# Reordering a VectorE slot and splitting one output projection in the mixer of a one-layer language model tower

## The chip, the cores and the metric

The kernel runs as one program on one core of a Trainium2 chip. The metric is the device time of one execution, in microseconds; the median of several runs counts.

## The reference, cut to what matters

The input is 4 x 512 token ids. An embedding row is looked up (with a sparse trained correction), then a Mamba-like mixer is added, then a ternary-weight feed-forward layer. The change is inside the mixer:

```python
xn = rms(layernorm(h));  z, xc, B, C, dt = split(xn @ in_proj_w.T)    # 3072 channels of z and of xc
xc = silu(conv_b + sum(conv_w[:, k] * shifted(xc, k) for k in range(4)))
h_t = exp(A*dt_t) * h_(t-1) + B_t x_t ;  y_t = C_t h_t + D x_t       # 48 heads of 64, state 128
y = rms(y) * silu(z) * inner_norm_w ;  out = y @ out_proj_w.T          # 3072 -> 512
```

## The kernel before

The mixer walks 12 groups of 4 heads (256 channels, two channel tiles), and within a group 16 slots, one for each tile of 128 tokens (4 sequences of 4 chunks). The loop over groups is a hardware loop for groups 1 to 10, and groups 0 and 11 are written out. `body(g, s)` exists once for every engine, and gives that engine's instructions of slot `s`, in order; each engine runs its own list in order, and the engines meet only at semaphores. All orders are written out by hand.

Products in float32 are made from two halves: `hi` is the rounded value, `lo` the rest, and three matmul passes (hi by hi, hi by lo, lo by hi) are added in one PSUM bank. `split_products` issues the passes; a pass can have a wait before it.

On TensorE a slot holds: `p_d` of the next slot (L722, one matmul, the slot's first), one input projection `p_proj` for a later sequence (L738, 12 matmuls; slots with s % 4 of 0 and 1 make x, those of 2 and 3 make z), the output projection `p_o` of the token tile of slot s-2 (L746 or L749, 6 matmuls), `p_y` (8 small matmuls, L769 and L771), in slots with s % 4 of 2 and 3 the transposes `p_xt` (L779), and in slots with s % 4 below 3 the state product `p_s` (L785). `p_proj` has two banks, and a slot's projection waits until VectorE has finished with the one of two slots before (L731, L733). `p_o` has one bank: it waits for VectorE's addition of the slot before (L740, `acc_done`). `p_xt` waits for VectorE's L953.

On VectorE a slot holds, in this order: `gate` = y * z (L938), `g_lo` = gate - g_hi (L943, which waits for ScalarE's rounding `g_hi`, L840, itself waiting for `gate`), in slot 2 the two low halves of the output weights `wo_lo` (L891), in slots with s % 4 of 2 and 3 the last step of silu (L953), then either three taps of the convolution and a short fix-up (L966, L970; s % 4 of 1 and 2) or the last step of z's silu (L975; s % 4 of 0 and 3), the product `m_t` (L983), in some slots further weight halves or a piece of the ternary weights (L987, L989), `acc` (L994: adds the finished `p_o` to the sum), `y` (L1002), `c_dec` for the next slot (L1011), and `h_next` (L1018, s % 4 below 3), the recurrent state that the next slot's `p_y` needs.

ScalarE makes the exponentials, `x_dec`, `g_hi`, `sq`, `e_last` (which `m_t` waits for) and the high halves; those of the output weights, `wo_hi` (L801), stand at the end of its slot 1. GpSimd adds the squares `y_acc` in even slots (L1039) and makes `h_dec` (L1056) after `h_next`. SP's queue issues every transfer of the mixer.

In slot 2 the three passes of `p_o` are already ordered so that the one with `wo_lo` comes last:

```python
last = split_products(p_o[:, :], (y_hi, w_hi, rounded), (y_lo, w_hi, rest),
                      (y_hi, w_lo, (w_lo_done, 6, g, 6)))
```

Of the kernel before, what the change touches and what calls it, by code (L numbers as in the profile page):

```python
# [32 lines left out]
ALU = mybir.AluOpType  # L33
# [16 lines left out]
SLOTS = BATCH * CHUNKS  # L50
# [443 lines left out]
def mixer(nc, d, k):  # L494
# [4 lines left out]
    with ExitStack() as ctx:  # L499
# [33 lines left out]
        gate = sb("gate", [P, GT, P])  # L533
# [11 lines left out]
        p_o = bank("p_o", [P, DIM])  # L545
# [34 lines left out]
        def exists(g, slot):  # L580

            return not isinstance(g, int) or 0 <= g * SLOTS + slot < GROUPS * SLOTS
# [121 lines left out]

        @block.tensor
        def _(pe):
            def split_products(out, *passes):


                for p, (w, x, before) in enumerate(passes):  # L710
                    if before is not None:
                        wait(pe, *before)
                    for c in range(len(w)):
                        last = pe.matmul(out, w[c], x[c], start=(p == 0 and c == 0),  # L714
                                         stop=(p == len(passes) - 1 and c == len(w) - 1))
                return last

            def body(g, s):
# [20 lines left out]
                if exists(g, s - 2):  # L739
                    wait(pe, acc_done, 16, g, s - 2)  # L740
                    y_hi, y_lo = ([y_part[:, s % 2, c, :] for c in range(GT)] for y_part in (g_hi, g_lo))
                    w_hi, w_lo = ([w[:, c, :] for c in range(GT)] for w in (wo_hi, wo_lo))
                    rounded, rest = (ghi_done, 16, g, s - 1), (glo_done, 16, g, s - 1)
                    if s == 2:
                        wait(pe, w_hi_done, 6, g, 6)
                        last = split_products(p_o[:, :], (y_hi, w_hi, rounded), (y_lo, w_hi, rest),  # L746
                                              (y_hi, w_lo, (w_lo_done, 6, g, 6)))
                    else:
                        last = split_products(p_o[:, :], (y_hi, w_hi, rounded), (y_hi, w_lo, None),  # L749
                                              (y_lo, w_hi, rest))  # L750
                    last.then_inc(o_done, 1)
                i, q = s // CHUNKS, s % CHUNKS
                if exists(g, s):
                    wait(pe, y_done, 16, g, s - 1)
# [27 lines left out]
                if q < CHUNKS - 1 and exists(g, s):  # L782
                    wait(pe, xdec_done, 12, g, state_count(i, q))
                    wait(pe, h_done, 12, g, state_count(i, q) - 1)
                    pe.matmul(p_s[:, 0:GC], k["b_tok"][:, s % SLOTS, :],  # L785
                              x_dec[:, :, :].rearrange("p h c -> p (h c)"), start=True, stop=True
                              ).then_inc(s_done, 1)
            groups(pe, body)

        @block.scalar  # L790
# [95 lines left out]
        def _(dve):  # L886
# [37 lines left out]
                                  ).then_inc(piece_done, 1)  # L924


            def body(g, s):
                if s == -4:
                    parameters(0)
# [3 lines left out]
                if exists(g, s - 1):  # L933
# [3 lines left out]
                    wait(dve, z_done, 8, g, x_count(i, GT - 1))  # L937
                    dve.tensor_tensor(gate[:, :, :], y[:, :, :],  # L938
                                      z2[:, i % 2, :, q * P:(q + 1) * P], ALU.mult).then_inc(gate_done, 1)
                if exists(g, s - 1):  # L940
                    wait(dve, ghi_done, 16, g, s)
                    wait(dve, o_done, 16, g, s - 3)
                    dve.tensor_tensor(g_lo[:, (s - 1) % 2, :, :], gate[:, :, :], g_hi[:, (s - 1) % 2, :, :],  # L943
                                      ALU.subtract).then_inc(glo_done, 1)

                if s == 2:
                    for n in range(2):
                        weight_lo(g, n)

                i, j, is_x = kind(s)  # L950
                if j in (2, 3) and exists(g, s + 2):
                    wait(dve, xth_done, 8, g, x_count(i, j - 2))
# [4 lines left out]
                if s > -4 and exists(g, s + 3):  # L957
                    if is_x:
                        n = x_count(i, j)
                        wait(dve, par_done, PAR, g, PAR * (i // BATCH) + PAR)  # L960
                        wait(dve, tap_done, 8, g, n)
                        cv = conv[:, i % 2, j, :]
                        for tap in (2, 1, 0):
                            back = TAPS - 1 - tap
                            wait(dve, conv_done, 8 * TAP_OPS, g, TAP_OPS * (n - 1) + back - 1)
                            dve.scalar_tensor_tensor(out=cv[:, back:], in0=p_proj[j % 2][:, 0:SEQ - back],  # L966
                                                     scalar=half[:, 6 * j + tap:6 * j + tap + 1], in1=cv[:, back:],
                                                     op0=ALU.mult, op1=ALU.add).then_inc(conv_done, 1)
                        wait(dve, conv_done, 8 * TAP_OPS, g, TAP_OPS * n - 1)
                        dve.tensor_tensor(cv[:, 0:TAPS - 1], cv[:, 0:TAPS - 1], head_in[:, j, :], ALU.add  # L970
                                          ).then_inc(conv_done, 1)
                    else:
                        n = x_count(i, j - GT)
                        wait(dve, zth_done, 8, g, n)
                        dve.scalar_tensor_tensor(out=z2[:, i % 2, j - GT, :], in0=z2[:, i % 2, j - GT, :], scalar=1.0,  # L975
                                                 in1=p_proj[j % 2][:, :], op0=ALU.add, op1=ALU.mult
                                                 ).then_inc(z_done, 1)
                if exists(g, s + 1):

                    wait(dve, e_done, 16, g, s + 2)  # L980
                    wait(dve, elast_done, 16, g, s + 2)
                    m_now = m_t[:, (s + 1) % 2, :, :]
                    dve.tensor_tensor(m_now, m_now,  # L983
                                      k["cb"][:, (s + 1) % SLOTS, :].unsqueeze(1).to_broadcast([P, GH, P]), ALU.mult
                                      ).then_inc(m_done, 1)
# [2 lines left out]
                if s in PIECE_SLOTS:  # L988
                    round_piece(g, PIECE_SLOTS.index(s))  # L989
                i, q = s // CHUNKS, s % CHUNKS  # L990
                if exists(g, s - 2):
                    wait(dve, o_done, 16, g, s - 1)
                    t = (s - 2) % SLOTS
                    dve.tensor_tensor(k["acc"][:, t, :], k["acc"][:, t, :], p_o[:, :], ALU.add  # L994
                                      ).then_inc(acc_done, 1)
                if exists(g, s):
                    wait(dve, y_mm, 16, g, s + 1)
                    wait(dve, x_done, 8, g, x_count(i, GT - 1))
# [15 lines left out]
                if exists(g, s):  # L1014
                    if q < CHUNKS - 1:
                        wait(dve, s_done, 12, g, state_count(i, q))
                        wait(dve, hdec_done, 12, g, state_count(i, q))
                        dve.tensor_tensor(h_next[:, :, :], h_dec[:, :, :],  # L1018
                                          p_s[:, 0:GC].rearrange("p (h c) -> p h c", h=GH), ALU.add
                                          ).then_inc(h_done, 1)  # L1020
                if s == 15 and exists(g, SLOTS):

                    tables(g + 1)
# [595 lines left out]
```

## Time and profile before

| what | us |
|---|---|
| median of 3 runs | 1697.71 (1693.85 to 1702.05) |
| the profiled execution | 1701.68 |
| its span | 1699.9 |
| TensorE busy in the span | 1507.9 |
| VectorE busy in the span | 1380.3 |

The profile describes one execution; its rows add up to its own span. The mixer's slots run from about 165 to 1438 us. The length of a matmul contains the time in which it drains beside the next one, so cadence is read from one start to the next. A time in brackets behind an instruction is how long its engine stood idle before it, and what ended that.

### The profile page before, as it was taken

The page shows a single profiled execution, that of the slowest core. Times are in us where ns is not written, and L with a number is a line of the kernel's source. Part 1 is how long each engine was busy: PE and PEld are TensorE (multiplying, and loading weights), DVE is VectorE, ACT ScalarE, POOL GpSimd, SP SyncE. Part 2 cuts the span into 40 slices and gives each one's busy share as a digit, 9 for nine tenths or more (in the row PEclk, how much of TensorE's full clock was granted, in tenths as well). Part 3 has the DMA queues.
Part 4 walks back from the last instruction along what each step waited for, and adds up shares of the span by engine and source line. Part 5 has one row for each costly group of instructions (what it writes and reads, how often), then busy time and mean ns, then how long its engine had stood idle before and what let it go on. Part 6 is the DMA issues. An engine that isn't in the chain of part 4 may idle for free. (4 is left out here: it accounts for less than half of the span.)

```text
span 1699.9 us, 33969 instructions
## 1 busy us (share of the span) xinstructions
PE 1507.9 (89%) x8882; PEld 1089.5 (64%) x8882; DVE 1380.3 (81%) x2956; ACT 1042.7 (61%) x2312; POOL 427.6 (25%) x441
## 2 busy tenths in 40 slices
PE   4467999999999999999999999999999997189998
PEld 1256777777767777677776777767777775044443
DVE  5844888888888888888888888888888885888886
ACT  3633666666666666576665766656656563178786
POOL 4330221222212222122221222212222121054452
PEclk9989999999999999999999999999999998599999
DMA  9612222221222222222222221222212212600000
GB/s 295 216 39 75 65 76 72 72 86 60 73 70 73 86 60 76 75 66 85 60 78 73 67 84 60 79 73 64 86 60 74 78 49 79 253 7 19 19 25 32
DMA packets 74936, 133.50 MB, mean 79 GB/s; under 512 B 11780, under 2 KB 23694, under 8 KB 72920
## 3 DMA queue, kind: packets, MB, share of 16 engines
q1 hardware_dynamic: 73512, 127.93, 23.4%
q0 software_dynamic: 1280, 4.20, 0.9%
q14 instruction: 120, 0.98, 0.2%
q8 instruction: 24, 0.39, 0.1%
HBM read 116.22 MB, written 15.86 MB: 78 GB/s over the span
## 5 line engine op out<-in xcount | busy, mean ns | idle before, releaser
L714 PE MATMUL p_proj<-x_hi,wi_hi 128*128 128x512 f32 x768 | 218.1, 406 | 23.6 <-DVE conv L970 13.5
L966 DVE SCALAR_TENSOR_TENSOR conv<-p_proj,half,conv 128x511 f32<-128x511 f32 (+2 forms) x288 | 214.9, 746 | 7.5 <-ACT conv L858 0.7
L714 PE MATMUL p_proj<-x_lo,wi_hi 128*128 128x512 f32 x768 | 211.8, 398 | 0.0
L714 PE MATMUL p_proj<-x_hi,wi_lo 128*128 128x512 f32 x768 | 211.0, 396 | 0.0
L1039 POOL TENSOR_TENSOR y_acc<-y_acc,sq 128x256 f32<-128x256 f32 x192 | 179.3, 934 | 101.6 <-ACT sq L843 94.1
L943 DVE TENSOR_TENSOR g_lo<-gate,g_hi 128x256 fp32r<-128x256 f32 x192 | 81.7, 426 | 145.8 <-ACT g_hi L840 145.8
L714 PEld LDWEIGHTS p_proj<-x_hi,wi_hi 128*128 128x128 f32 x768 | 139.7, 190 | 75.3 <-DVE conv L970 34.3
L873 ACT ACTIVATE th_x<-conv 128x512 f32<-128x512 f32 x96 | 60.7, 632 | 206.2 <-DVE conv L970 206.1
L1056 POOL TENSOR_TENSOR h_dec<-h_next,e_row 128x256 f32<-128x256 f32 x96 | 69.8, 727 | 404.7 <-DVE h_next L1018 404.7
L1056 POOL TENSOR_TENSOR h_dec<-h_first,e_row 128x256 f32<-128x256 f32 x48 | 31.8, 662 | 543.9 <-DVE c_dec L1011 543.9
L824 ACT ACTIVATE m_t<-p_d 128x512 f32<-128x512 f32 x192 | 114.0, 594 | 88.3 <-PE p_d L722 66.8
L714 PEld LDWEIGHTS p_proj<-x_lo,wi_hi 128*128 128x128 f32 x768 | 145.0, 189 | 35.6
L714 PEld LDWEIGHTS p_proj<-x_hi,wi_lo 128*128 128x128 f32 x768 | 144.8, 189 | 34.9
L771 PE MATMUL p_y<-m_t,x_tok 128*64 128x128 f32 x1536 | 152.1, 277 | 0.0
L834 ACT ACTIVATE x_dec<-x_tok,e_last 128x64 f32<-128x64 f32 x576 | 151.3, 334 | 0.0
L714 PE MATMUL p_o<-wo_lo,g_hi 128*128 128x512 f32 x384 | 122.9, 401 | 27.6 <-DVE wo_lo L891 27.6
L1011 DVE TENSOR_TENSOR c_dec<-e_row,c_t 128x512 f32<-128x512 f32 x192 | 131.1, 683 | 11.9 <-DMA e_row<-ecum_scratch 11.9
L840 ACT ACTIVATE g_hi<-gate 128x256 fp32r<-128x256 f32 x192 | 79.2, 413 | 98.6 <-DVE gate L938 97.6
L983 DVE TENSOR_TENSOR m_t<-m_t,cb 128x512 f32<-128x512 f32 x192 | 133.2, 693 | 3.3 <-ACT e_last L847 2.7
L1224 PE MATMUL p_w<-tern,q_t 128*128 128x512 bf16 x512 | 121.3, 387 | 15.1 <-DVE ff_h L1452 11.2
L994 DVE TENSOR_TENSOR acc<-acc,p_o 128x512 f32<-128x512 f32 x192 | 130.2, 678 | 5.2 <-PE p_o L714 5.0
L1329 POOL TENSOR_TENSOR u<-ff_h,g 128x512 f32<-128x512 f32 x64 | 95.6, 1504 | 152.2 <-DVE ff_h L1452 151.8
(187 smaller groups left out, 3184.7 us busy)
## 6 DMA issues: line engine op xcount, KB each, us to landing
e_row<-ecum_scratch SPq DMA_DIRECT2D x192, 256.0 KB, 3.3
w_raw<-in_w_ffn SPq DMA_DIRECT2D x12, 1024.0 KB, 8.1
stage<-in_w_in SPq DMA_DIRECT2D x48, 256.0 KB, 3.5
stage<-in_w_ffn SPq DMA_DIRECT2D x48, 256.0 KB, 3.6
cols<-cum_scratch SPq DMA_DIRECT2D x384, 2.0 KB
stage<-in_w_out SPq DMA_DIRECT2D x24, 256.0 KB, 2.8
tern_scratch<-piece SPq DMA_DIRECT2D x48, 128.0 KB, 1.8
tern<-tern_scratch SPq DMA_DIRECT2D x12, 512.0 KB, 5.8
```

The costliest lines, as they stand in the source:

```text
L714: last = pe.matmul(out, w[c], x[c], start=(p == 0 and c == 0), stop=(p == len(passes) - 1 and c == len(w) - 1))
L771: last = pe.matmul(to, x_tok[:, i % 2, q, h * HEAD:(h + 1) * HEAD], m_t[:, s % 2, h, :], start=False, stop=True)
L824: act.activation(m_t[:, (s + 1) % 2, :, :], p_d[:, :, :], ACT.Relu, scale=-1.0).then_inc(relu_done, 1)
L834: ins = act.activation(x_dec[:, h, :], x_tok[:, i % 2, q, h * HEAD:(h + 1) * HEAD], ACT.Identity, scale=e_last[:, s % 2, h:h + 1])
L966: dve.scalar_tensor_tensor(out=cv[:, back:], in0=p_proj[j % 2][:, 0:SEQ - back], scalar=half[:, 6 * j + tap:6 * j + tap + 1], in1=cv[:, ba ...
L983: dve.tensor_tensor(m_now, m_now, k["cb"][:, (s + 1) % SLOTS, :].unsqueeze(1).to_broadcast([P, GH, P]), ALU.mult).then_inc(m_done, 1)
L994: dve.tensor_tensor(k["acc"][:, t, :], k["acc"][:, t, :], p_o[:, :], ALU.add).then_inc(acc_done, 1)
L1011: dve.tensor_tensor(c_dec[:, :, :], e_row[:, :, :], k["c_t"][:, at].unsqueeze(1).to_broadcast([P, GH, P]), ALU.mult).then_inc(cdec_done, 1)
L1039: pool.tensor_tensor(k["y_acc"][:, at], k["y_acc"][:, at], sq[:, j, :, :].rearrange("p n t -> p (n t)"), ALU.add).then_inc(sqa_done, 1)
L1056: pool.tensor_tensor(h_dec[:, :, :], state[:, :, :], e_row[:, :, P - 1:P].to_broadcast([P, GH, HEAD]), ALU.mult).then_inc(hdec_done, 1)
L1224: last = pe.matmul(p[n % 2][:, :], q_t[:, t[1] % 2, w * KT + c, :], tern[:, w, at:at + DIM], start=(c == 0), stop=(c == KT - 1))
L1329: pool.tensor_tensor(u3[:, t[1] % 2, at], h[:, t[1] % 2, at], g3[:, at], ALU.mult).then_inc(u3_ready, 1)
```

## The change

VectorE: `g_lo` moves behind the taps (or behind z's step) and before `m_t`, in every slot. The two `wo_lo` of slot 2 move to slot 1: one between `acc` and `y`, the other behind `h_next`. In slot 2 alone `acc` moves from before `y` to behind `h_next`. TensorE: in slot 2 the first two passes of `p_o` stay, and the third, with `wo_lo`, is issued as the last work of the slot, behind `p_s`; the bank stays open in between.

```diff
--- before.py
+++ after.py
@@ -704,15 +704,15 @@
 
         @block.tensor
         def _(pe):
-            def split_products(out, *passes):
+            def split_products(out, *passes, begun=False, more=False):
 
 
                 for p, (w, x, before) in enumerate(passes):
                     if before is not None:
                         wait(pe, *before)
                     for c in range(len(w)):
-                        last = pe.matmul(out, w[c], x[c], start=(p == 0 and c == 0),
-                                         stop=(p == len(passes) - 1 and c == len(w) - 1))
+                        last = pe.matmul(out, w[c], x[c], start=(p == 0 and c == 0 and not begun),
+                                         stop=(p == len(passes) - 1 and c == len(w) - 1 and not more))
                 return last
 
             def body(g, s):
@@ -743,12 +743,10 @@
                     rounded, rest = (ghi_done, 16, g, s - 1), (glo_done, 16, g, s - 1)
                     if s == 2:
                         wait(pe, w_hi_done, 6, g, 6)
-                        last = split_products(p_o[:, :], (y_hi, w_hi, rounded), (y_lo, w_hi, rest),
-                                              (y_hi, w_lo, (w_lo_done, 6, g, 6)))
+                        split_products(p_o[:, :], (y_hi, w_hi, rounded), (y_lo, w_hi, rest), more=True)
                     else:
-                        last = split_products(p_o[:, :], (y_hi, w_hi, rounded), (y_hi, w_lo, None),
-                                              (y_lo, w_hi, rest))
-                    last.then_inc(o_done, 1)
+                        split_products(p_o[:, :], (y_hi, w_hi, rounded), (y_hi, w_lo, None),
+                                       (y_lo, w_hi, rest)).then_inc(o_done, 1)
                 i, q = s // CHUNKS, s % CHUNKS
                 if exists(g, s):
                     wait(pe, y_done, 16, g, s - 1)
@@ -785,6 +783,8 @@
                     pe.matmul(p_s[:, 0:GC], k["b_tok"][:, s % SLOTS, :],
                               x_dec[:, :, :].rearrange("p h c -> p (h c)"), start=True, stop=True
                               ).then_inc(s_done, 1)
+                if s == 2:
+                    split_products(p_o[:, :], (y_hi, w_lo, (w_lo_done, 6, g, 6)), begun=True).then_inc(o_done, 1)
             groups(pe, body)
 
         @block.scalar
@@ -924,6 +924,11 @@
                                   ).then_inc(piece_done, 1)
 
 
+            def add_output(g, s):
+                wait(dve, o_done, 16, g, s - 1)
+                t = (s - 2) % SLOTS
+                dve.tensor_tensor(k["acc"][:, t, :], k["acc"][:, t, :], p_o[:, :], ALU.add).then_inc(acc_done, 1)
+
             def body(g, s):
                 if s == -4:
                     parameters(0)
@@ -937,16 +942,6 @@
                     wait(dve, z_done, 8, g, x_count(i, GT - 1))
                     dve.tensor_tensor(gate[:, :, :], y[:, :, :],
                                       z2[:, i % 2, :, q * P:(q + 1) * P], ALU.mult).then_inc(gate_done, 1)
-                if exists(g, s - 1):
-                    wait(dve, ghi_done, 16, g, s)
-                    wait(dve, o_done, 16, g, s - 3)
-                    dve.tensor_tensor(g_lo[:, (s - 1) % 2, :, :], gate[:, :, :], g_hi[:, (s - 1) % 2, :, :],
-                                      ALU.subtract).then_inc(glo_done, 1)
-
-                if s == 2:
-                    for n in range(2):
-                        weight_lo(g, n)
-
                 i, j, is_x = kind(s)
                 if j in (2, 3) and exists(g, s + 2):
                     wait(dve, xth_done, 8, g, x_count(i, j - 2))
@@ -975,6 +970,11 @@
                         dve.scalar_tensor_tensor(out=z2[:, i % 2, j - GT, :], in0=z2[:, i % 2, j - GT, :], scalar=1.0,
                                                  in1=p_proj[j % 2][:, :], op0=ALU.add, op1=ALU.mult
                                                  ).then_inc(z_done, 1)
+                if exists(g, s - 1):
+                    wait(dve, ghi_done, 16, g, s)
+                    wait(dve, o_done, 16, g, s - 3)
+                    dve.tensor_tensor(g_lo[:, (s - 1) % 2, :, :], gate[:, :, :], g_hi[:, (s - 1) % 2, :, :],
+                                      ALU.subtract).then_inc(glo_done, 1)
                 if exists(g, s + 1):
 
                     wait(dve, e_done, 16, g, s + 2)
@@ -988,11 +988,10 @@
                 if s in PIECE_SLOTS:
                     round_piece(g, PIECE_SLOTS.index(s))
                 i, q = s // CHUNKS, s % CHUNKS
-                if exists(g, s - 2):
-                    wait(dve, o_done, 16, g, s - 1)
-                    t = (s - 2) % SLOTS
-                    dve.tensor_tensor(k["acc"][:, t, :], k["acc"][:, t, :], p_o[:, :], ALU.add
-                                      ).then_inc(acc_done, 1)
+                if exists(g, s - 2) and s != 2:
+                    add_output(g, s)
+                if s == 1:
+                    weight_lo(g, 0)
                 if exists(g, s):
                     wait(dve, y_mm, 16, g, s + 1)
                     wait(dve, x_done, 8, g, x_count(i, GT - 1))
@@ -1018,6 +1017,10 @@
                         dve.tensor_tensor(h_next[:, :, :], h_dec[:, :, :],
                                           p_s[:, 0:GC].rearrange("p (h c) -> p h c", h=GH), ALU.add
                                           ).then_inc(h_done, 1)
+                if s == 1:
+                    weight_lo(g, 1)
+                if s == 2:
+                    add_output(g, s)
                 if s == 15 and exists(g, SLOTS):
 
                     tables(g + 1)
```

## Rows read from the trace of the kernel before

**Rows 1.** Part 1 of the page: engines, busy us, share, instructions.
```profile
PE 1507.9 (89%) x8882; PEld 1089.5 (64%) x8882; DVE 1380.3 (81%) x2956; ACT 1042.7 (61%) x2312; POOL 427.6 (25%) x441
```

**Rows 2.** Part 5 of the page: busy, mean ns, idle before, what ended it.
```profile
L943 DVE TENSOR_TENSOR g_lo<-gate,g_hi 128x256 fp32r<-128x256 f32 x192 | 81.7, 426 | 145.8 <-ACT g_hi L840 145.8
...
L714 PE MATMUL p_o<-wo_lo,g_hi 128*128 128x512 f32 x384 | 122.9, 401 | 27.6 <-DVE wo_lo L891 27.6
```

**Rows 3.** Timeline of TensorE: start us, length us, instruction. Mostly the slots' first matmul.
```profile
178.08 0.58 PE L722 MATMUL p_d<-rows,cols 128*128 128x512 f32 x1
...
276.51 0.58 PE L722 MATMUL p_d<-rows,cols 128*128 128x512 f32 x1
...
722.58 0.48 PE L722 MATMUL p_d<-rows,cols 128*128 128x512 f32 x1
...
728.54 0.58 PE L722 MATMUL p_d<-rows,cols 128*128 128x512 f32 x1
728.96 1.09 PE L714 MATMUL p_proj<-x_hi,wi_hi 128*128 128x512 f32 x4
...
740.33 0.66 PE L779 MATMUL p_xt<-ident_f,conv 128*128 128x128 f32 x4
...
741.07 0.58 PE L722 MATMUL p_d<-rows,cols 128*128 128x512 f32 x1
...
822.90 0.58 PE L722 MATMUL p_d<-rows,cols 128*128 128x512 f32 x1
...
829.02 0.48 PE L722 MATMUL p_d<-rows,cols 128*128 128x512 f32 x1
...
1337.94 0.58 PE L722 MATMUL p_d<-rows,cols 128*128 128x512 f32 x1
...
1403.69 0.58 PE L722 MATMUL p_d<-rows,cols 128*128 128x512 f32 x1
```

**Rows 4.** Timeline of TensorE, slots 1, 2 and 11 of one group; waits in brackets.
```profile
699.96 0.58 PE L722 MATMUL p_d<-rows,cols 128*128 128x512 f32 x1
...
713.74 0.73 PE L714 MATMUL p_o<-wo_lo,g_hi 128*128 128x512 f32 x2 [2.41 <-DVE wo_lo L891]
...
767.11 1.20 PE L714 MATMUL p_proj<-x_hi,wi_hi 128*128 128x512 f32 x4 [0.58 <-DVE conv L970]
```

**Rows 5.** Timeline of VectorE, slot 2 of the same group.
```profile
710.93 0.43 DVE L943 TENSOR_TENSOR g_lo<-gate,g_hi 128x256 fp32r<-128x256 f32 x1 [0.56 <-ACT g_hi L840]
711.27 2.41 DVE L891 SCALAR_TENSOR_TENSOR wo_lo<-stage,half,wo_hi 128x512 fp32r<-128x512 f32 x2
713.60 0.68 DVE L953 SCALAR_TENSOR_TENSOR conv<-th_x,conv 128x512 f32<-128x512 f32 x1
714.21 2.30 DVE L966 SCALAR_TENSOR_TENSOR conv<-p_proj,half,conv 128x511 f32<-128x511 f32 x3
...
716.71 0.69 DVE L983 TENSOR_TENSOR m_t<-m_t,cb 128x512 f32<-128x512 f32 x1
...
717.92 0.60 DVE L1002 SCALAR_TENSOR_TENSOR y<-conv,d_chan,p_y 128x128 f32<-128x128 f32 x2
...
719.04 0.41 DVE L1018 TENSOR_TENSOR h_next<-h_dec,p_s 128x256 f32<-128x256 f32 x1
719.37 0.42 DVE L938 TENSOR_TENSOR gate<-y,z 128x256 f32<-128x256 f32 x1
```

**Rows 6.** Timeline of ScalarE, slots 0 and 1 of the same group.
```profile
699.94 0.19 ACT L847 ACTIVATE e_last<-m_t 128x4 f32<-128x4 f32 x1
...
705.48 1.33 ACT L801 ACTIVATE wo_hi<-stage,half 128x512 fp32r<-128x512 f32 x2
```

**Rows 7.** Timeline of GpSimd, slot 2 of the same group.
```profile
711.28 1.85 POOL L1039 TENSOR_TENSOR y_acc<-y_acc,sq 128x256 f32<-128x256 f32 x2 [0.43 <-ACT sq L843]
```

**Rows 8.** Groups of VectorE instructions over the whole run, shapes apart.
```profile
L1349 DVE SCALAR_TENSOR_TENSOR acc<-acc,ff_r,ff_resid 128x512 f32<-128x512 f32 x16 | 11.8, 740 | 1.2 <-DMA ff_resid<-resid_scratch 1.0
```

**Rows 9.** Windows: length, busy us (count) by engine, PEclk, DMA share, GB/s.
```profile
290.00:292.00 2.00, 2.00 (x18) 1.67 (x17) 1.90 (x4) 0.00 (x0) 0.00 (x0) 0.50 0.13 38
```

## Prediction

> **What bounds the kernel now.** First I read the busy shares [rows 1]: TensorE at 89% leads, VectorE has 81%, and both have little air inside the mixer. Then the costliest groups with their idle time [rows 2]: TensorE stands 27.6 us before the p_o pass that needs wo_lo, and VectorE stands 145.8 us before g_lo, 192 times. VectorE's idle time matters only where TensorE later waits for VectorE, so the third view is TensorE's timeline, cut at p_d, the first matmul of each slot.
>
> Slots that wait for nothing last 5.96 (s % 4 = 0, 722.58 to 728.54), 12.53 for the next two together (728.54 to 741.07) and 6.12 (the last of four, 822.90 to 829.02) [rows 3]. Four of them make 24.61, a group of 16 slots 98.44 us. The real period is (1337.94 - 276.51) / 10 = 106.14, so 7.70 us of a group are stall, 77.0 in ten groups. Group 0 from its slot 2 (178.08) to 276.51 took 98.43, against 98.44 less one slot of about 6.08, which is 92.36: 6.1 more. Group 11 from slot 1 to slot 11 (1337.94 to 1403.69) took 65.75 against 61.75 (12.53 + 6.12 + 24.61 + 18.49): 4.0 more. All stalls of the mixer together: 87.1 us, 5% of the run. That is what the change can win.
>
> Where they are: slots 1 to 3 of one group last 722.58 - 699.96 = 22.62 against 18.65, so 3.97 of the 7.70, of which 2.41 is the wait for wo_lo. Most of the rest is of one kind: a projection that waits for the taps of the slot before (0.58 in slot 11) [rows 3, 4].
>
> **VectorE's new order.** From starts in slot 2 [rows 5]: g_lo 0.34 (gate has its shape, so 0.34 too), wo_lo pair 2.33, L953 0.61, taps with fix-up 2.50, m_t and acc 1.21, y and c_dec 1.12, h_next 0.33. Before g_lo the engine stands 0.56 here, 0.76 in the mean (145.8 / 192) [rows 2]. The change takes g_lo and this wait from between gate and the taps: 0.9 to 1.1 us earlier in every slot with taps. Nothing is lost behind them, since the taps take 2.50 and ScalarE has g_hi ready after some 0.5. Who waits for the later g_lo is TensorE's lo pass of the next slot, which lies a whole projection further back: I cost it at nothing. In slots with z's step the cover is about 0.6, so a remainder of the wait stays, but there VectorE has air: its slot without extras is 3.95 (gate, g_lo, z's step at the 0.61 of L953, m_t and acc, y and c_dec, h_next) or 4.23 (a further 0.61, no h_next) against TensorE's 5.96 and 6.12. In slots 8 to 11, where VectorE also makes weight halves, its lag adds up over the slots, and so does what the change takes off it: three waits of some 0.56 and one g_lo, 2.0 us at slot 11's L953. The 3.7 us of stall outside slots 1 to 3 (7.70 - 3.97) are waits of 0.6 and less apart, and I take them as gone but for 0.3 us a group: walking slots 8 to 11 with these lengths leaves slot 11 an air that I estimate at only 0.1 to 0.3.
>
> **Slots 1 to 3, step by step** (0 is the start of TensorE's slot 1, 699.96 in the group shown). In slot 1 m_t can start when e_last ends, 699.94 + 0.19, with its signal +0.23 [rows 6]. Then m_t, acc, y, c_dec, h_next, gate of the usual lengths: 0.23 + 1.21 + 1.12 + 0.33 + 0.34 = 3.23; taps to 5.73; g_lo 6.07; m_t and acc 7.28. Here the first wo_lo comes. Its operand wo_hi is ready at 706.14 or before, +6.2 [rows 6], so it doesn't wait. What does it cost? In the trace 1.17 each, always beside GpSimd's y_acc (711.28, two operations of 0.93) [rows 5, 7]. The nearest row without GpSimd is the same kind of instruction, column scalar and two SBUF inputs of 128x512, L1349, 740 ns [rows 8], 0.66 from start to start. In slot 1 there is no y_acc at that time. Bounds 0.66 and 1.17; I take 0.66. The Trainium skill (SBUF — State Buffer, Who interferes with whom) says that a VectorE instruction with two SBUF inputs and a GpSimd instruction that reads SBUF exclude each other, for the whole instruction. By that rule the slow 1.17 is the contention and goes away; it also says that moved two-input work such as g_lo could meet y_acc elsewhere, which in slots with taps it doesn't, for y_acc then runs beside the taps, whose one input is in PSUM.
>
> So wo_lo to 7.94, y and c_dec 9.06, h_next 9.39, second wo_lo 10.05, gate 10.39, L953 11.00 (result at 11.07), taps 13.50. TensorE: slot 2 starts at 6.08; its p_y comes near 10.3 and needs h_next (written 9.5): no wait, 0.8 of air. Its p_xt stands 0.74 before the end of a slot [rows 3], and now also before the moved pass (0.47), so at 12.53 - 0.74 - 0.47 = 11.32 against 11.07: no wait, 0.2 of air. The pass at the slot's end finds wo_lo long ready. Slot 3's projection would start at 12.53 + 0.42 = 12.95 (p_d to p_proj as at 728.96) but needs the taps, 13.50 + 0.05: 0.60 of stall. Then p_o of slot 3 needs acc, which in slot 2 now stands behind h_next: 13.50 + 0.34 + 0.61 + 1.12 + 0.33 + 0.68 = 16.6, against a projection of three passes that ends at 16.4 or 16.5: 0.15 to 0.2. With 0.15 for restarting, slots 1 to 3 keep 0.95 of their 3.97. With wo_lo at 1.17 each (1.0 more) p_xt would wait 0.8 and the taps 0.2 more: 1.95. No DMA is added or moved; SP's loads of the weight pieces wait for wo_lo and come earlier.
>
> **The sum.** 1701.7 (profiled execution; span 1699.9) - 87.1 + 12 x 0.95 (11.4) + 12 x 0.3 (3.6) = 1629.6. The median of before is 4 us under its profiled execution. Part of that is TensorE's clock: behind the wait for wo_lo the granted clock fell in some groups, here to 0.50, the lower level of 1.2 GHz [rows 9], after TensorE had stood for 2.4 us. These falls are inside the 106.14, and I expect none after stalls of 0.6, so I don't take the 4 us off again. Forecast 1630.
>
> **The rivals.**
> - A, all as above: 1630. Chance 0.55.
> - B, wo_lo stays at 1.17: 12 x 1.0 more, 1642. For it: no row here shows wo_lo itself alone. Chance 0.17.
> - C, many small misses: outside slots 1 to 3 half of the 3.7 stays (1.6 a group more than taken, 19 us), or the clock still falls in half of the groups: 1650. For it: air of 0.1 to 0.3 only. Chance 0.13.
> - D, the wait only moves: slots 1 to 3 keep their 3.97, because two wo_lo ahead of gate delay L953 and the taps as before: 1701.7 - 87.1 + 47.6 = 1662. Against it: g_lo, its wait and acc leave the path, 2 us. Chance 0.08.
> - E, nothing to gain, because VectorE's idle time is only the other face of TensorE's pace: 1698. Against: TensorE's waits name the taps. Chance 0.02.
> - F, slower: the first wo_lo now stands ahead of y, c_dec and h_next, and TensorE's slot 2 hangs on these. If wo_hi came later than +7.3, each us would go straight onto the group. It has 1.1 of air, and 0.8 behind it; to be slower than before it had to be 9 us late in every group, some 1710. Against: wo_hi starts right behind ScalarE's other work, not at a transfer. Chance 0.03.
> - Better than A, near 1616, every stall gone: 0.02.
>
> **How the numbers follow.** Range: the floor is 1615; up to 1652 takes in A, B and most of C, with 0.8 of the chance. A change of under 0.5% can't be told from none here. Faster: A to D and the best case, 0.95; same 0.02 (E); slower 0.03 (F).
>
> **What would show it.** TensorE's p_o pass with wo_lo without idle time before it, p_d to p_d of slots 1 to 3 near 19.6; wo_lo at 740 ns; idle time before g_lo from 145.8 to under 40; L714 p_proj's waits for L970 only in slot 3; a group's period near 99.7; no granted clock of 0.5 inside the mixer. Wrong would be: idle before p_xt or p_y in slot 2 (B, D), waits in slots 11 and 15 (C), a period over 103 (D).

## The result, and the profile after

The changed kernel takes 1636.45 us (median of 4 runs, 1632.32 to 1637.25) against 1698.12 us before (4 runs, 1693.85 to 1702.05): ratio 0.9632, interval 0.9604 to 0.9661. It is 61.7 us faster; 1630 was forecast. Run again together with the last experiments it takes 1638.2 us (5 runs), ratio 0.9632 (0.961 to 0.9654).

Part 1 of the page of the changed kernel answers to [rows 1]:

```profile
PE 1474.9 (90%) x8859; PEld 1081.3 (66%) x8882; DVE 1384.6 (85%) x2956; ACT 1042.7 (64%) x2312; POOL 434.4 (27%) x441
```

The groups of TensorE and VectorE with their idle time, which answer to [rows 2], in the changed kernel:

```profile
L714 PE MATMUL p_o<-wo_lo,g_hi 128*128 128x512 f32 x384 | 121.3, 397 | 0.0
L714 PE MATMUL p_o<-wo_hi,g_hi 128*128 128x512 f32 x384 | 121.5, 397 | 9.0 <-DVE acc L930 8.8
L777 PE MATMUL p_xt<-ident_f,conv 128*128 128x128 f32 x384 | 62.8, 286 | 2.3 <-DVE conv L948 2.3
...
L976 DVE TENSOR_TENSOR g_lo<-gate,g_hi 128x256 fp32r<-128x256 f32 x192 | 81.2, 423 | 53.2 <-ACT g_hi L840 53.2
L983 DVE TENSOR_TENSOR m_t<-m_t,cb 128x512 f32<-128x512 f32 x192 | 155.1, 808 | 4.4 <-ACT e_last L847 2.7
L891 DVE SCALAR_TENSOR_TENSOR wo_lo<-stage,half,wo_hi 128x512 fp32r<-128x512 f32 x24 | 17.9, 746 | 0.0
```

The wait for wo_lo is 0.0 instead of 27.6 us, that before g_lo 53.2 instead of 145.8, and wo_lo takes 746 ns. One group became slower: m_t, 808 ns in the mean (the page of before had 693).

One group of GpSimd became slower too: h_dec<-h_next, 1041 ns in the mean (the page of before had 727).

TensorE's timeline (start and length in us), the first matmuls of slot 2 of group 0, of slot 1 of groups 1 and 11, and of slot 11 of group 11, as in [rows 3]:

```profile
178.96 0.58 PE L722 MATMUL p_d<-rows,cols 128*128 128x512 f32 x1
...
271.62 0.58 PE L722 MATMUL p_d<-rows,cols 128*128 128x512 f32 x1
...
1278.18 0.58 PE L722 MATMUL p_d<-rows,cols 128*128 128x512 f32 x1
...
1339.97 0.58 PE L722 MATMUL p_d<-rows,cols 128*128 128x512 f32 x1
```

A group now takes (1278.18 - 271.62) / 10 = 100.66 us, 5.48 less, 54.8 in ten groups. Group 0 from slot 2 on lost 98.43 - 92.66 = 5.8, group 11 up to slot 11 65.75 - 61.79 = 4.0. Between these points the mixer is 64.5 us shorter. What is left of stall per group is 100.66 - 98.44 = 2.22. I take it apart by p_d to p_d, as the mean over the ten looped groups of what a slot lasts above 5.96, 6.08, 6.45 or 6.12:

| slot | before | after |
|---|---|---|
| 0 | 0.0 | 0.47 |
| 1 | 0.61 | 0.0 |
| 2 | 3.78 | 0.62 |
| 3 | 0.25 | 1.18 |
| 7 | 0.27 | 0.0 |
| 11 | 1.90 | 0.0 |
| 12 and 14 together | 0.10 | 0.0 |
| 15 | 0.80 | 0.0 |

Where it sits is in TensorE's timeline of the changed kernel, slots 0 to 3 of one group (waits in brackets):

```profile
673.09 0.70 PE L783 MATMUL p_s<-x_dec,b_tok 128*128 128x256 f32 x2 [0.27 <-ACT x_dec L834]
673.44 0.58 PE L722 MATMUL p_d<-rows,cols 128*128 128x512 f32 x1
...
685.23 0.66 PE L777 MATMUL p_xt<-ident_f,conv 128*128 128x128 f32 x4 [0.25 <-DVE conv L948]
685.73 0.60 PE L783 MATMUL p_s<-x_dec,b_tok 128*128 128x256 f32 x2
685.97 0.81 PE L714 MATMUL p_o<-wo_lo,g_hi 128*128 128x512 f32 x2
686.61 0.40 PE L722 MATMUL p_d<-rows,cols 128*128 128x512 f32 x1
687.66 1.21 PE L714 MATMUL p_proj<-x_hi,wi_hi 128*128 128x512 f32 x4 [0.65 <-DVE conv L965]
...
690.90 0.74 PE L714 MATMUL p_o<-wo_hi,g_hi 128*128 128x512 f32 x2 [0.16 <-DVE acc L930]
```

Slot 1 starts at 673.44 here, so 0 of the prediction is 673.44. The moved pass at 685.97 waits for nothing. VectorE's timeline of the same group shows why p_xt and the taps are late:

```profile
671.11 0.43 DVE L943 TENSOR_TENSOR gate<-y,z 128x256 f32<-128x256 f32 x1 [2.99 <-issue]
671.46 0.68 DVE L970 SCALAR_TENSOR_TENSOR z<-z,p_proj 128x512 f32<-128x512 f32 x1
673.47 0.43 DVE L976 TENSOR_TENSOR g_lo<-gate,g_hi 128x256 fp32r<-128x256 f32 x1 [1.33 <-ACT g_hi L840]
673.85 1.24 DVE L983 TENSOR_TENSOR m_t<-m_t,cb 128x512 f32<-128x512 f32 x1
...
681.38 0.75 DVE L891 SCALAR_TENSOR_TENSOR wo_lo<-stage,half,wo_hi 128x512 fp32r<-128x512 f32 x1
...
683.50 0.74 DVE L891 SCALAR_TENSOR_TENSOR wo_lo<-stage,half,wo_hi 128x512 fp32r<-128x512 f32 x1
684.16 0.42 DVE L943 TENSOR_TENSOR gate<-y,z 128x256 f32<-128x256 f32 x1
684.49 0.68 DVE L948 SCALAR_TENSOR_TENSOR conv<-th_x,conv 128x512 f32<-128x512 f32 x1
685.10 2.31 DVE L961 SCALAR_TENSOR_TENSOR conv<-p_proj,half,conv 128x511 f32<-128x511 f32 x3
...
689.22 0.69 DVE L1010 TENSOR_TENSOR c_dec<-e_row,c_t 128x512 f32<-128x512 f32 x1 [0.16 <-DMA e_row<-ecum_scratch]
...
690.16 0.68 DVE L930 TENSOR_TENSOR acc<-acc,p_o 128x512 f32<-128x512 f32 x1
```

And GpSimd's timeline of the changed kernel, beside that m_t and beside the second wo_lo:

```profile
673.81 1.90 POOL L1042 TENSOR_TENSOR y_acc<-y_acc,sq 128x256 f32<-128x256 f32 x2 [4.98 <-ACT sq L843]
...
683.65 2.00 POOL L1059 TENSOR_TENSOR h_dec<-h_next,e_row 128x256 f32<-128x256 f32 x1 [5.70 <-DVE h_next L1017]
```

m_t started 0.04 us behind y_acc and took 1.24 instead of 0.69. From there on every step of VectorE has the length that the prediction gave it: from m_t's end at 675.09 the taps of slot 2 start at 685.10, 10.0 later (predicted: from 0.84 to 11.00, 10.2). They start at +11.66 instead of +11.00, 0.66 late: 0.55 from m_t's length, 0.18 because m_t itself started at +0.41 instead of +0.23, less 0.07 won on the way.

There is a second meeting of the two engines. GpSimd's h_dec behind h_next of slot 1 starts at 683.65, inside a run of three VectorE instructions that each read two operands in SBUF (the second wo_lo from 683.50, gate, L948 to 685.17), and takes 2.00. In the kernel before it took 0.74 at the same place:

```profile
710.11 0.74 POOL L1056 TENSOR_TENSOR h_dec<-h_next,e_row 128x256 f32<-128x256 f32 x1 [5.77 <-DVE h_next L1018]
```

SP may load the next e_row only when h_dec is done (`load_e` waits for `hdec_done`), so the load goes out 12.38 us behind the start of slot 1 instead of about 11.1. c_dec of slot 2 then waits for it to land, and acc, which the change put behind c_dec and h_next, passes the wait on to TensorE. In each of the nine groups of the loop in which p_o of slot 3 waits for acc, that wait (0.15 to 0.57 us) equals c_dec's wait for e_row (0.14 to 0.56) within 0.02 us.

### The profile page after: what moved, and what is told of

Same layout as the page of the kernel before. It is cut to its first block and busy times, and to the rows that moved or that the text cites. A ratio compares the mean times of both kernels' runs of the same rounds, so it can differ in the third digit from the quotient of the medians.

```text
span 1630.5 us, 33946 instructions
## 1 busy us (share of the span) xinstructions
PE 1474.9 (90%) x8859; PEld 1081.3 (66%) x8882; DVE 1384.6 (85%) x2956; ACT 1042.7 (64%) x2312; POOL 434.4 (27%) x441
## 5 line engine op out<-in xcount | busy, mean ns | idle before, releaser
L714 PE MATMUL p_proj<-x_hi,wi_hi 128*128 128x512 f32 x768 | 212.9, 399 | 12.1 <-DVE conv L965 6.7
L1059 POOL TENSOR_TENSOR h_dec<-h_next,e_row 128x256 f32<-128x256 f32 x96 | 100.0, 1041 | 370.5 <-DVE h_next L1017 370.5
L1042 POOL TENSOR_TENSOR y_acc<-y_acc,sq 128x256 f32<-128x256 f32 x192 | 156.7, 816 | 128.4 <-ACT sq L843 120.8
L714 PEld LDWEIGHTS p_proj<-x_hi,wi_hi 128*128 128x128 f32 x768 | 143.9, 190 | 47.2 <-DVE conv L965 12.6
L983 DVE TENSOR_TENSOR m_t<-m_t,cb 128x512 f32<-128x512 f32 x192 | 155.1, 808 | 4.4 <-ACT e_last L847 2.7
L1227 PE MATMUL p_w<-tern,q_t 128*128 128x512 bf16 x496 | 116.9, 382 | 17.2 <-DVE ff_h L1455 12.5
L714 PE MATMUL p_o<-wo_hi,g_hi 128*128 128x512 f32 x384 | 121.5, 397 | 9.0 <-DVE acc L930 8.8
L976 DVE TENSOR_TENSOR g_lo<-gate,g_hi 128x256 fp32r<-128x256 f32 x192 | 81.2, 423 | 53.2 <-ACT g_hi L840 53.2
L826 ACT ACTIVATE m_t<-m_t 128x512 f32<-128x512 f32 x192 | 121.5, 633 | 6.1
```

The costliest lines, as they stand in the source:

```text
L714: last = pe.matmul(out, w[c], x[c], start=(p == 0 and c == 0 and not begun), stop=(p == len(passes) - 1 and c == len(w) - 1 and not more))
L826: act.activation(m_t[:, (s + 1) % 2, :, :], m_t[:, (s + 1) % 2, :, :], ACT.Exp, scale=-1.0).then_inc(e_done, 1)
L983: dve.tensor_tensor(m_now, m_now, k["cb"][:, (s + 1) % SLOTS, :].unsqueeze(1).to_broadcast([P, GH, P]), ALU.mult).then_inc(m_done, 1)
L1042: pool.tensor_tensor(k["y_acc"][:, at], k["y_acc"][:, at], sq[:, j, :, :].rearrange("p n t -> p (n t)"), ALU.add).then_inc(sqa_done, 1)
L1059: pool.tensor_tensor(h_dec[:, :, :], state[:, :, :], e_row[:, :, P - 1:P].to_broadcast([P, GH, HEAD]), ALU.mult).then_inc(hdec_done, 1)
L1227: last = pe.matmul(p[n % 2][:, :], q_t[:, t[1] % 2, w * KT + c, :], tern[:, w, at:at + DIM], start=(c == 0), stop=(c == KT - 1))
```

## Experiments

The ratio of every run is to the kernel before in the same job. Two theories stood at the start: that most of the gain comes from g_lo and its wait leaving the path to the taps, and that it comes from the 2.4 us wait for wo_lo.

**g_lo alone.** In the kernel before, only this moved (line numbers of code are left out in all diffs):

```diff
                     dve.tensor_tensor(gate[:, :, :], y[:, :, :], ...).then_inc(gate_done, 1)
-                if exists(g, s - 1):
-                    ...g_lo...
                 ...L953, taps or z's step...
+                if exists(g, s - 1):
+                    ...g_lo...
                 if exists(g, s + 1):
                     ...m_t...
```

> The kernel before with g_lo alone moved behind the taps; wo_lo, the third pass and acc stay where they were. Theory 1 (most of the gain is the 0.9 to 1.1 us that g_lo and its wait take from between gate and the taps): all stalls outside slots 1 to 3 go, slot 1's too, and in slot 2 the two wo_lo start right behind gate, about 1 us earlier and the first of them before y_acc, so TensorE's wait for wo_lo falls from 2.4 to 0.3 to 1.0 us: 1640 to 1650 us, ratio 0.966 to 0.972. Theory 2 (the wait for wo_lo, 27.6 us and the falls of the clock behind it, is what was won): the wait stays near 2 us and the time is 1660 to 1675, ratio 0.978 to 0.986.

1644.24 us, ratio 0.9671 (0.9646 to 0.9696), period 101.45. Theory 1 holds by the time and by the stalls outside slots 1 to 3: one edit brings 0.0329 of the 0.0368. Slots 7, 11, 12, 14 and 15 are at their floor. A detail missed: TensorE's wait in slot 2 is larger than the 0.3 to 1.0 that I gave, in its timeline

```profile
691.77 0.73 PE L714 MATMUL p_o<-wo_lo,g_hi 128*128 128x512 f32 x2 [1.54 <-DVE wo_lo L891]
```

and VectorE's beside GpSimd's says why: the first wo_lo starts at 689.44 beside h_dec (to 690.01), the second runs beside y_acc from 690.44, so neither escapes:

```profile
689.44 2.27 DVE L891 SCALAR_TENSOR_TENSOR wo_lo<-stage,half,wo_hi 128x512 fp32r<-128x512 f32 x2
691.63 1.22 DVE L948 SCALAR_TENSOR_TENSOR conv<-th_x,conv 128x512 f32<-128x512 f32 x1
```

GpSimd's:

```profile
689.27 0.74 POOL L1056 TENSOR_TENSOR h_dec<-h_next,e_row 128x256 f32<-128x256 f32 x1 [5.03 <-DVE h_next L1018]
690.44 1.86 POOL L1039 TENSOR_TENSOR y_acc<-y_acc,sq 128x256 f32<-128x256 f32 x2 [0.43 <-ACT sq L843]
```

**The rest alone.** The changed kernel with g_lo back directly behind gate (the diff above, reversed).

> The changed kernel with g_lo back behind gate; the moves of wo_lo, of the third pass and of acc stay. Theory 1: the 3.7 us a group outside slots 1 to 3 stay, slots 1 to 3 keep about 2.8 of their 3.97, and the falls of the clock go (8 us): 1698 - 12 x 1.2 - 8 = 1676 us, ratio 0.987, p_xt of slot 2 waits about 1.0 and the taps 0.8 us. Theory 2: 1650 to 1660, ratio 0.975.

1681.57 us, ratio 0.989 (0.9864 to 0.9916), period 104.49. Theory 1 holds, though 1676 was expected. The stalls outside slots 1 to 3 are back (0.27, 1.91, 0.05, 0.17, 0.81 in slots 7, 11, 12, 14, 15; only slot 14 differs from before by more than 0.01, by 0.12), and slots 1 to 3 keep 0.57 + 1.52 + 0.75 = 2.84, where 2.8 was expected. The two parts' gains sum to 0.0329 + 0.0110 = 0.0439, and both together bring 0.0368, so they overlap by 0.007, some 12 us. In slot 2 both runs lack the falls of the clock (below), and both have lost part of the same stall: of 3.78 us one keeps 1.77, the other 1.52.

**What y_acc does to wo_lo.** The kernel before, with y_acc of slot 2 on 4 columns:

```diff
-                    at = slice(((s - 2) % SLOTS) * P, ((s - 2) % SLOTS + 2) * P)
+                    wide = 4 if s == 2 else 2 * P
+                    at = slice(((s - 2) % SLOTS) * P, ((s - 2) % SLOTS) * P + wide)
...
-                                           sq[:, j, :, :].rearrange("p n t -> p (n t)"), ALU.add
+                                           sq[:, j, :, :].rearrange("p n t -> p (n t)")[:, 0:wide], ALU.add
```

> The kernel before, with y_acc of slot 2 cut to 4 of its 256 columns (that part of the sum of squares is left out); nothing else changes. Theory (wo_lo takes 1.24 us beside y_acc only because the two exclude each other): wo_lo takes 0.74 to 0.76 each, TensorE's wait for it falls from 2.4 to 1.4, and the time falls by 12 us and up to 8 more where the clock no longer falls: 1678 to 1686. Rival (1.24 us is wo_lo's own time in slot 2): nothing changes, 1698.

1679.68 us, ratio 0.9882 (0.9858 to 0.9906). The group of wo_lo over the run and TensorE's wait:

```profile
L891 DVE SCALAR_TENSOR_TENSOR wo_lo<-stage,half,wo_hi 128x512 fp32r<-128x512 f32 x24 | 16.9, 744 | 0.0
```

Its wait in TensorE's timeline, slot 2 of one group:

```profile
706.54 0.73 PE L714 MATMUL p_o<-wo_lo,g_hi 128*128 128x512 f32 x2 [1.40 <-DVE wo_lo L891]
```

So the 1.24 us before were contention with GpSimd and nothing else. The Trainium skill (SBUF — State Buffer, Who interferes with whom) gives the rule, a VectorE instruction with two SBUF inputs against a GpSimd one that reads SBUF; this run (744 ns instead of 1242) and the next (m_t 0.69 instead of 1.24) agree with it.

**m_t of slot 0 out of y_acc's way.** The changed kernel, with

```diff
+                if s == 0 and exists(g, s - 2):
+                    add_output(g, s)
                 if exists(g, s + 1):
                     ...m_t...
...
-                if exists(g, s - 2) and s != 2:
+                if exists(g, s - 2) and s != 2 and not (s == 0):
                     add_output(g, s)
```

> The changed kernel with acc of slot 0 put before m_t, so that m_t no longer starts beside y_acc, and acc, with one operand in PSUM, does. Theory: m_t of slot 0 takes 0.69 instead of 1.24, VectorE reaches slot 2's taps 0.5 us earlier, the waits of slots 2 and 3 (0.25, 0.65, 0.2 to 0.6) lose 0.6 to 0.8 a group, in ten groups 6 to 8 us: ratio to the kernel before 0.959 to 0.960. Rival: those waits hang on something else (the loop's restart), or the collision moves on to acc: no change, 0.963.

1629.19 us, ratio 0.958 (0.956 to 0.9601), period 100.16, 0.50 less than the changed kernel's, where 0.6 to 0.8 was expected. VectorE's timeline in slot 0:

```profile
671.98 0.42 DVE L976 TENSOR_TENSOR g_lo<-gate,g_hi 128x256 fp32r<-128x256 f32 x1 [1.75 <-ACT g_hi L840]
672.33 0.68 DVE L930 TENSOR_TENSOR acc<-acc,p_o 128x512 f32<-128x512 f32 x1
672.92 0.69 DVE L985 TENSOR_TENSOR m_t<-m_t,cb 128x512 f32<-128x512 f32 x1
```

acc has one operand in PSUM and keeps its 0.68, though GpSimd's y_acc starts with it at 672.33; m_t is back at 0.69. Slot 2's stall falls from 0.62 to 0.21. TensorE's trace has no wait in slot 2 any more, so the 0.21 is none. The changed kernel's first looped group shows the same: without any wait slot 2 lasts 0.20 more and slot 3 0.15 less than the floor.

**The restart of the loop.** The changed kernel, with SP's transfers of the output weights in slot 1, behind load_rows:

```diff
-                if s == 0:
-                    for n in range(2):
-                        load_weights(g, n, d["w_out"][g, n])
                 if -1 <= s and exists(g, s + 2):
                     load_rows(g, s + 2)
+                if s == 1:
+                    for n in range(2):
+                        load_weights(g, n, d["w_out"][g, n])
```

> The changed kernel with SP's two transfers of the output weights issued 7 us later, in slot 1, so that they don't run while ScalarE and VectorE restart the loop over groups. Theory (the restart, 2.6 to 3.5 us of issue time against 1.1 to 2.3 before, is lengthened by these transfers): it falls by 0.5 us or more, p_s of slot 0 no longer waits for x_dec (0.3 to 0.7), and slots 0 to 3 win 0.5 to 1.0 a group: 5 to 10 us faster than the changed kernel, ratio 0.957 to 0.960. Rival: the restart takes what it takes, whatever the queue carries: no change, 0.963.

1626.39 us, ratio 0.9575 (0.9552 to 0.9599), period 100.03. VectorE's idle time at the restart is now 2.1 to 2.4 in the nine times that the loop goes back, instead of 2.75 to 3.5, and slot 0 is at its floor of 5.96. The period is 0.63 shorter, within the 0.5 to 1.0 expected. That the weights' transfers lengthened the restart is shown. The other transfers near the restart (cols, e_row) go out at the same time as in the changed kernel.

The traces of the kernels also hint at the path. The transfers wait for VectorE to free their buffer. The kernel before issued the first 0.51 us behind the start of slot 0; in the changed kernel VectorE is ahead, and it goes out up to 0.9 us before that start; in this run it goes out 8.07 us behind it. Each time that the loop goes back, the trace has two 8 KB packets of kind "instruction" on queue 14 about that time. All times in the table are us from the start of TensorE's slot 0, medians of nine groups:

| kernel | both instruction packets done | ScalarE's first instruction | VectorE's first instruction |
|---|---|---|---|
| before | 1.79 | 3.22 | 3.32 |
| changed | 2.58 | 3.92 | 3.97 |
| this run | 1.75 | 3.13 | 3.19 |

So the packets are done 0.8 us later in the changed kernel, whose weights' transfers land from 1.8 us on and so are moving data at that time, and both engines start about 0.7 later. In the kernel before these transfers land from 3.3 us on, and nothing is late. That the engines wait for these packets is inferred from the times and not shown by a run of its own.

**Both of these.** The two diffs together.

> Both of the last two edits on the changed kernel. If both theories hold their gains add up only in part, since both shorten the same lag of VectorE ahead of slot 2: 9 to 14 us under the changed kernel, ratio 0.955 to 0.958. If neither holds: 0.963.

1625.5 us, ratio 0.9565 (0.9545 to 0.9586), period 99.61. As expected the gains overlap.

**The third pass in place.** The changed kernel, with

```diff
-                        split_products(p_o[:, :], (y_hi, w_hi, rounded), (y_lo, w_hi, rest), more=True)
+                        split_products(p_o[:, :], (y_hi, w_hi, rounded), (y_lo, w_hi, rest),
+                                       (y_hi, w_lo, (w_lo_done, 6, g, 6))).then_inc(o_done, 1)
...
-                if s == 2:
-                    split_products(p_o[:, :], (y_hi, w_lo, (w_lo_done, 6, g, 6)), begun=True).then_inc(o_done, 1)
```

> The changed kernel with the third pass of slot 2 directly behind the other two; all of VectorE's order stays as changed. Theory 1: wo_lo is ready at about +10.6 us, the pass comes up at +10.3, so TensorE waits 0.2 to 0.4 there and that much less for the taps: the same time within 3 us. Theory 2 (the move of the pass matters): the full wait reappears, 1 us or more a group, 1648 us or more.

1635.77 us, ratio 0.9628 (0.96 to 0.9655): no difference from the changed kernel. Theory 1 holds. Its wait for wo_lo is 0.34, and that for the taps shrinks from 0.65 to 0.36. Once wo_lo is made in slot 1, moving the pass only changes which of two waits is paid.

**The third pass in place, and acc of slot 2 back before y.** In addition to the last diff:

```diff
-                if exists(g, s - 2) and s != 2:
+                if exists(g, s - 2):
                     add_output(g, s)
...
-                if s == 2:
-                    add_output(g, s)
```

> As the run with the pass in place, and acc of slot 2 back before y. Theory 1: TensorE's p_o of slot 3 no longer waits for acc (0.16 to 0.57 us a group in the changed kernel), and y, c_dec and h_next of slot 2, 0.6 us later, have air: 3 us faster than the changed kernel, about 1633. Rival: h_next or c_dec 0.6 us later stops TensorE's p_y of slot 3, and the time is the same or up to 5 us longer.

1628.85 us, ratio 0.9594 (0.9575 to 0.9612): 7 us better than with the pass alone in place, and some 4 us better than expected. p_o of slot 3 no longer waits for acc.

**acc of slot 2 alone back before y.** The last diff without the one before it.

> The changed kernel with acc of slot 2 alone back before y; the third pass stays at the slot's end. Theory (the wait of slot 3's p_o for acc costs 0.2 to 0.6 us a group, and VectorE comes to acc at about +15, after the third pass has ended at +13.4, so that acc has nothing to wait for): the wait goes, 3 to 7 us faster, as in the run with both moves undone, 1629. Rival (acc has to stand behind h_next because the pass ends late): VectorE stands before acc and the time is the same or longer.

1628.08 us, ratio 0.9579 (0.9562 to 0.9597), against 1638.2 for the changed kernel in the same job. That is 10 us faster, where 3 to 7 was expected. Slot 3's stall falls from 1.26 to 0.65. So acc behind h_next costs some 0.6 us a group and buys nothing: the moved pass ended at 684.51 and VectorE came to acc at 686.19.

The 0.6 has two parts. In the changed kernel, run again here, every looped group but the first has a slot 3 that lasts 1.0 above the floor plus p_o's wait for acc (0.04 to 0.86, in the mean 0.40), and that wait is c_dec's wait for e_row; here slot 3 lasts 0.73 above the floor in all of them. So about 0.3 comes from acc's place alone and the rest from the late e_row, which acc's place lets through. In this run h_dec still takes 2.00, but c_dec comes 0.6 later, waits in two groups only (0.15 and 0.05), and acc stands ahead of it.

> The changed kernel itself, as the yardstick for the two others of this job: 1634 to 1637 us, ratio 0.963 to the kernel before.

1638.2 us, a little above the 1634 to 1637 expected.

**Everything that helped.** g_lo behind the taps and wo_lo in slot 1 as changed; the pass in place; acc of slot 2 before y; acc of slot 0 before m_t; the transfers in slot 1.

> Everything that helped at once: g_lo behind the taps, wo_lo in slot 1, third pass in place, acc of slot 2 before y, acc of slot 0 before m_t, output weights' transfers 7 us later. Theory: slot 0 and 1 at 5.96 and 6.08, slot 2 at 6.5 to 6.7, slot 3 at 6.1 to 6.4, 2 to 5 us below the version with the last two edits alone (1625.5): 1621 to 1623, 12 to 14 us under the changed kernel. Rival: the floor of TensorE's slots is reached already, and it stays at 1625.

1614.72 us (5 runs, 1612.46 to 1618.27), ratio 0.9507 (0.9486 to 0.9528): 23 us under the changed kernel of the same job, which is more than I expected. Its period is 98.91, 0.47 above the floor, and TensorE's timeline has one wait a group left:

```profile
660.35 0.48 PE L722 MATMUL p_d<-rows,cols 128*128 128x512 f32 x1
...
666.31 0.58 PE L722 MATMUL p_d<-rows,cols 128*128 128x512 f32 x1
...
672.39 0.58 PE L722 MATMUL p_d<-rows,cols 128*128 128x512 f32 x1
...
678.88 0.58 PE L722 MATMUL p_d<-rows,cols 128*128 128x512 f32 x1
...
679.82 1.20 PE L714 MATMUL p_proj<-x_hi,wi_hi 128*128 128x512 f32 x4 [0.35 <-DVE conv L964]
...
685.64 0.48 PE L722 MATMUL p_d<-rows,cols 128*128 128x512 f32 x1
```

Slots 0 to 2 last 5.96, 6.08 and 6.49, slot 3 6.76. The pass in place waits for nothing either:

```profile
676.53 0.66 PE L714 MATMUL p_o<-wo_lo,g_hi 128*128 128x512 f32 x2
```

I had let the edits' gains overlap more than they do. This run lies 10.8 us under the one with the two edits of slot 0 (1625.5, measured in another job), about what acc of slot 2 before y brought alone (10.1): that gain seems to add up in full, while those of the two slot 0 edits overlap.

## Why the prediction was right, step by step

- **The floor and the 87.1 us.** Right. Every slot outside 0, 2 and 3 runs, within 0.02 us, at the length read from the unstalled slots of before.
- **g_lo and its wait off the path to the taps.** Right, and the largest part: alone it brings 54 us. I left 0.3 us a group for thin air in slots 11 and 15; nothing was needed.
- **wo_lo at 0.66 from start to start.** Right: 746 ns in the trace after, 744 with y_acc taken away. Rival B is out.
- **The waits of slots 2 and 3.** Here the sum was off: 0.95 was forecast, 0.62 + 1.18 = 1.80 measured. The taps' share held (0.60 and 0.15 forecast, 0.73 measured with acc back in its place), and so did most of what acc's place costs by itself (0.15 to 0.2 forecast, about 0.3 measured). Two terms were put at nothing, and both are meetings of VectorE and GpSimd. The first: the step "moved two-input work such as g_lo could meet y_acc elsewhere, which in slots with taps it doesn't" looked only at slots with taps. In the other slots z's step no longer stands between g_lo and m_t, and m_t starts with y_acc: 1.24 for 0.69 in slot 0, 0.55 us straight onto the chain to p_xt and the taps of slot 2. The forecast gave p_xt 0.2 of air; it waits 0.25. The second: wo_lo was costed for VectorE only. GpSimd's h_dec beside it grows from 0.74 to 2.00, the load of e_row goes out 1.3 us later, and its landing holds c_dec, acc and p_o of slot 3 by 0.14 to 0.57 us.
- **Slot 0.** A third term was put at nothing: "No DMA is added or moved; SP's loads of the weight pieces wait for wo_lo and come earlier". The output weights' transfers came earlier too, 1.3 us in the group shown, and the restart of the loop grew with it: ScalarE stood for 2.80 us instead of 2.32 in that group, p_s waited for x_dec, and slot 0 lost 0.47 a group. VectorE's figure (2.99 instead of 1.31) is for the larger part that it arrives 1.05 us sooner; its first instruction comes 0.6 later.
- **The clock.** Right. Of 229 stretches of 5 us in the groups 0 to 10 nine had a granted clock below 0.97 before; in the changed kernel all show 1.00. They were also gone in the two runs in which TensorE's wait in slot 2 was 1.4 and 1.54 instead of 2.4. One reading was off: the group of [rows 9] had stood for 2.19 us, not for 2.4.
- **Rivals.** C and D are out by the table of slots: no waits in 11 and 15, and slots 1 to 3 keep 1.80 of their mean 4.64. F is out: the change is faster, and VectorE's idle time before wo_lo is 0.0. It stayed so in the run with the transfers in slot 1, which moved them by 8.9 us, not by the 7 expected.
- **The signs.** Most came as named. Three did not: idle time before g_lo fell to 53.2 and not under 40, the period is 100.66 and not near 99.7, and TensorE stood before p_xt in slot 2, which was named as a sign of B or D. Its cause was neither: wo_lo took 746 ns, and the wait was m_t's.
- **The sum.** It came within 3 us of the profiled execution (1632.32 against 1629.6) partly by luck. The mixer lost 64.5 us where 72.1 was forecast (87.1 less 15.0). Another 5.5 us went behind the last p_d (1418.53 before, 1354.65 after), where the sum had nothing: from there to the end of the span the profiled execution of before took 281.4 us, that of the changed kernel 275.9. 3.3 of these lie in the last slots of the mixer (19.8 against 16.5 us to the first p_out): in the execution of before the granted clock was 0.50 from 1429.81, and the last six pairs of p_o took 1.05 to 1.22 us a pair instead of 0.62 to 0.74. The other 2.2 lie in the rest of the program, which takes 261.6 in the profiled execution of before, 259.3 in that of the changed kernel and 259.7 to 261.6 in the others, so they are spread. The median of the changed kernel lies 6.5 us above the forecast, about what the mixer's miss comes to.

## What to carry to other kernels

When two engines are nearly equally loaded and meet at semaphores, cut the leading engine's timeline at one instruction per slot, take the shortest length of each kind of slot as the floor, and the sum of what is above it is all that reordering can win: here 7.7 us a group, of which the changed kernel keeps 2.2 and the best order 0.5. What stands between an engine's inputs and the result that the leading engine waits for should not include a wait for a third engine: move it behind. After a reorder check each VectorE instruction with two SBUF inputs anew against GpSimd's work, for a pause or an instruction that has gone may have been what kept them apart; and check GpSimd's work against VectorE's, for what it holds up can come back through a transfer. An engine that runs ahead also frees buffers sooner, so look at where the transfers go that wait for them.

## What the runs showed of the hardware

- The same VectorE instruction of 128x512 float32 with two SBUF inputs takes 744 to 746 ns alone and 1242 ns (median) beside a GpSimd addition of 128x256; m_t takes 0.69 and 1.16 to 1.27. acc, with one input in PSUM, keeps its 0.68 in the same place.
- It goes the other way too: a GpSimd product of 128x256 (h_dec) took 0.74, and 2.00 where it started 0.15 us behind the first of three such VectorE instructions in a row.
- Going back to the head of the hardware loop, ScalarE stood from its last instruction to its first for 2.25 to 2.47 us before, for 2.58 to 3.27 in the changed kernel, whose 256 KB transfers went out just before, and for 2.10 to 2.43 with these transfers in slot 1. VectorE's first instruction comes within 0.7 us of ScalarE's in every run, whenever VectorE had arrived.
- In the kernel before the granted clock fell to 0.5 at TensorE's wait in slot 2 (1.9 to 2.4 us) in six of the twelve groups, and at that place never in the runs with waits of 1.4 and 1.54 us. At the mixer's end, where TensorE waits at nearly every p_o, it fell beside a wait of 1.62 to 1.64 us in slot 13 in six runs; in the changed kernel and two other experiments it did not fall beside such a wait, so the length of one wait does not settle it.
